# Three C products handed to GpSimd, silu of z placed earlier, and the hand-over from the scan to the residual statistics cut into token tiles

**Profiler page.** One profiled execution on the slowest core, in us unless ns is written; L12 is line 12 of the kernel. 1 busy time (PEld: TensorE's weight loads), 2 busy tenths in 40 slices (PEclk: granted clock), 3 DMA queues, 4 the chain that ended last, 5 costly groups with the idle time before them and its releaser, 6 DMA issues.

```text
span 158.7 us, 2585 instructions; the slowest of 8 cores (158.0 to 158.7 us)
## 1 busy us (share of the span) xinstructions
PE 110.6 (70%) x476; PEld 68.8 (43%) x478; DVE 133.8 (84%) x307; ACT 91.5 (58%) x219; POOL 88.2 (56%) x89
## 2 busy tenths in 40 slices
PE   5989799954910310258677686967989879999970
PEld 2443333312200100045546364756558658778960
DVE  3688859999998996999999999997699973768742
ACT  3158455678999749765767546386048823333320
POOL 4329031799999979999967699900303000110462
PEclk9999999996555555555555555697899999999997
DMA  3810029999829943000000610000000000000001
GB/s 75 232 51 2 0 91 359 310 273 318 260 82 375 302 149 155 2 0 0 2 0 0 219 45 0 4 2 2 0 0 2 0 6 0 0 4 0 0 17 51
DMA packets 4027, 13.45 MB, mean 85 GB/s; under 512 B 374, under 2 KB 1926, under 8 KB 2988
## 3 DMA queue, kind: packets, MB, share of 16 engines
q1 hardware_dynamic: 4012, 13.29, 26.0%
HBM read 12.95 MB, written 0.34 MB: 84 GB/s over the span
## 4 chain that ended last, share of the span: by engine, by line
PE 37%; DVE 21%; issue 20%; ACT 14%; POOL 3%; DVEq 1%; ACTq 1%; POOLq 0%
PE Y L707 11%; PE HT L859 6%; DVE hc L1111 6%; PE G L871 5%; DVE hs L1098 4%; ACT Y L627 4%; PE CB L871 2%; PE HT L713 2%; PE Y L829 2%; PE HT L761 2%; PE Y L713 2%; DVE db L1081 2%; ACT CB L627 1%; POOL db L480 1%; ACT G L627 1%
## 5 line engine op out<-in xcount | busy, mean ns | idle before, releaser
L707 PE MATMUL Y<-fw,hc 128*128 128x128 f32 x128 | 28.4, 370 | 14.1 <-DVE hc L1111 14.1
L500 POOL TENSOR_TENSOR db<-dtu,b_bc 128x768 f32<-128x768 f32 x16 | 28.9, 1832 | 4.8 <-DVE hs L1098 3.5
L707 PEld LDWEIGHTS Y<-fw,hc 128*128 128x128 f32 x128 | 21.4, 194 | 23.4 <-issue 22.4
L480 POOL TENSOR_TENSOR db<-dtu,b_bc 128x1024 f32<-128x1024 f32 x8 | 18.9, 2362 | 1.3 <-DVE dtu L1043 0.9
L859 PE MATMUL HT<-xn1T,w_sb 128*128 128x384 f32 (+1 forms) x64 | 16.5, 383 | 0.0
L416 POOL TENSOR_SCALAR rs_r<-mv_r 128x3 f32<-128x3 f32 (+1 forms) x2 | 0.7, 344 | 25.7 <-DVE mv_r L904 25.7
L1098 DVE TENSOR_TENSOR_SCAN hs<-HT,db 128x770 f32<-128x770 f32 x8 | 14.0, 1754 | 0.0
L1098 DVE TENSOR_TENSOR_SCAN hs<-G,db 128x770 f32<-128x770 f32 x8 | 14.0, 1750 | 0.0
L477 POOL TENSOR_TENSOR db<-dtu,b_bc 128x512 f32<-128x512 f32 x8 | 10.5, 1314 | 6.0 <-DVE dtu L1040 6.0
L664 ACT ACTIVATE hT<-HT 128x384 f32<-128x384 f32 x16 | 7.7, 489 | 10.4 <-PE HT L859 10.3
L871 PE MATMUL G<-w_sb,hT 128*128 128x128 f32 x96 | 13.0, 279 | 0.4 <-ACT hT L660 0.4
(11 more groups left out here) (185 smaller groups left out, 262.3 us busy)
## 6 DMA issues: line engine op xcount, KB each, us to landing
b_bc<-b_rows SPq DMA_DIRECT2D x6, 1024.0 KB, 8.6
b_bc<-b_rows SPq DMA_DIRECT2D x4, 512.0 KB, 4.4
w_sb<-w SPq DMA_DIRECT2D x2, 1024.0 KB, 18.6
rw<-rest_w SPq DMA_DIRECT2D x1, 513.5 KB, 6.2
dtu<-c_rows SPq DMA_DIRECT2D x1, 512.0 KB, 3.9
u_own<-c_rows SPq DMA_DIRECT2D x1, 512.0 KB, 4.8
fw<-first_w SPq DMA_DIRECT2D x1, 327.0 KB, 3.9
xt<-x_before SPq DMA_DIRECT2D x1, 256.0 KB, 2.6
```

Source lines behind the costliest of these rows:

```text
L480: last = gp.tensor_tensor(halves(big(db, s)), halves(dtu[BEFORE][:, :]), b_bc[:, s * T:(s + 1) * T].unsqueeze(1).to_broadcast([P, H, T]), ...
L500: gp.tensor_tensor(halves(flat_db(n))[:, :, 1:], of_sub(dtu[OWN], j), part(b_bc[:, s * T:(s + 1) * T], j).unsqueeze(1).to_broadcast([P, H, ...
L707: return mm(dst, src, first("ident"), start=start, stop=stop, is_transpose=True)
```

**Starting point.**

| | before |
|---|---|
| time of the slowest core, 3 runs | 160.69, 161.19, 166.27 us |
| profiled execution | 160.44 us, span 158.7 us |
| busy in the span | VectorE 133.8 us (84%), TensorE 110.6 us (70%), ScalarE 91.5 us (58%), GpSimd 88.2 us (56%) |
| end of the carry stage and start of scan 0 | 64.14 us |
| product of step 15 starts | 103.54 us |
| first expert matmul | 117.20 us |
| VectorE waits for ScalarE in the last two blocks of the carry stage | 0.34 us and 0.94 us |
| silu of z on VectorE (start, length) | 105.92 us, 1.22 us |

**Reference program.**

```python
x = x + layernorm(mamba(layernorm(x)))        # x: (4, 1024, 128)
x = x + layernorm(moe(layernorm(x)))

# mamba(x), INNER = 256, D_STATE = 16
xn = x * rsqrt(mean(x**2) + 1e-6) * norm_scale
u, z = split(xn @ in_proj_w + in_proj_b)
u = silu(causal_conv4(u))
dt = clip(softplus((u @ dt_in_w + dt_in_b) @ dt_out_w + dt_out_b + dt_bias), 0.001, 0.1)
b, c = tanh(u @ b_proj_w + b_proj_b), tanh(u @ c_proj_w + c_proj_b)
h_t = exp(dt_t * a) * h_(t-1) + dt_t * u_t * b_t       # for 256 channels x 16 states
y_t = sum over states of h_t * c_t, + u_t * d
return x + (y * silu(z)) @ out_proj_w + out_proj_b

# moe(x): 8 experts of width 256, top 2 of the softmax, weights normalised
return sum_e combine[e] * (relu(x @ W1[e]) @ W2[e])
```

**Patch.** Five things are changed together. (1) The C products of steps 3, 7 and 11 are made by GpSimd instead of VectorE; C of those three states comes by DMA into the buffer `trow`, and GpSimd issues each such product just before its input product of five steps later. (2) `silu_z` moves from step 17 on VectorE to block 13 of the carry stage, with its two tanh on ScalarE from steps 4 and 6 to blocks 12 and 13; `mid_c` moves from block 13 to 14. (3) `transpose_y`, `times_z`, `project_out` and `add_x0` with its statistics signal and wait for each tile of 128 tokens, and every tile has a PSUM bank of its own. (4) TensorE spreads C of step n + 1 before it adds the product of step n - 1; steps 16 to 18 also take C from PSUM (`OPEN = 3`) and keep their decays in PSUM. (5) The table `WHEN` places most pieces of the first part one or so steps earlier, and `take_y` ahead of the decays of step 18.

```diff
+    POOL_C = (3, 7, 11)
+    OPEN = 3
...
-    c_rows = nc.dram_tensor("c_rows", (states, SUB[1]), F32, kind="Internal").ap()
+    c_rows = nc.dram_tensor("c_rows", (states, T), F32, kind="Internal").ap()
...
+        c_own = [trow[:, q * SUB[0]:(q + 1) * SUB[0]] for q in range(len(POOL_C))]
...
         CHAIN = Y[:, 0:T]
+        Y_TILES = [CHAIN, GB, GA[:, 0:T]]
...
                 return [HT, G][n % 2][:, 0:RUN[0]]
+            if n < states + OPEN:
+                return half(HT, n % 2)[:, 0:RUN[1]]
             return slot(decay_last, n - states, states, RUN[1])
...
+        def on_vector(n):
+            return n + 1 - sum(m <= n for m in POOL_C)
+        def wait_product(engine, n):
+            if n in POOL_C:
+                engine.wait_ge(hc_pool, POOL_C.index(n) + 1)
+            else:
+                engine.wait_ge(hc_done, on_vector(n))
+        def buffer_summed(n):
+            return n - HC + 1 + (n - HC + states - SKIP_AT) // states
...
-            if n < states:
-                return CB[n % 2][:, 0:SUB[0]]
+            if n < states + OPEN:
+                return CB[n % 2][:, 0:SUB[n // states]]
             q, at = divmod((n - states) * SUB[1], W)
...
-        def yT_of(j, h):
-            if H * SUB[j] <= T:
-                return CHAIN[:, h * SUB[j]:(h + 1) * SUB[j]]
-            return [CHAIN, GB][h][:, 0:SUB[j]]
+        def yT_of(t):
+            return Y_TILES[t][:, 0:inner]
+        def projected(t):
+            return Y_TILES[t][:, inner:inner + d_model]
...
+        EXPERTS_LAST = [17.02] + [17.4 + 0.2 * e for e in range(1, n_exp)]
         WHEN = {
-            "take_y": (0, 16.05), "transpose_y": (1, 16.2), "times_z": (1.5, 16.2), "project_out": (2, 16.4),
-            "add_x0": (3, 16.4), "rstd_r": (3.5, 16.4), "add_x": (4, 16.6), "look_y": (8, 16.65), "rstd_y": (8.5, 16.65),
-            "silu_z": (1, LAST + 1), "keep_clock": (3, 4), "complete": (17.15, 17.9),
-            "transpose_x1": (5, 16.58), "take_xn1T": (5, 16.58), "gate": (6.5, 16.7), "rank": (10, 17), "exp_logits": (12, 16.72),
-            "weigh": (13, 17.15),
-            "expert_in": list(zip((6, 7.5, 10.5, 13.5, 15.5, 16.25, 16.55, 16.75), (17.4 + 0.2 * e for e in range(n_exp)))),
-            "relu": list(zip((6, 7.5, 10.5, 13.5, 15.5, 16.25, 16.55, 16.75), (17.4 + 0.2 * e for e in range(n_exp)))),
-            "expert_out": list(zip((9, 12, 15, 16.05, 16.5, 16.6, 17.05, 17.2), (17.7 + 0.2 * e for e in range(n_exp)))),
-            "mix": list(zip((14.5, 16.1, 16.3, 16.5, 16.7, 17.1, 17.25, 17.3), (17.7 + 0.2 * e for e in range(n_exp)))),
+            "take_y": (-2, 16.05), "transpose_y": (1, 16.2), "times_z": (1.2, 16.2), "project_out": (2, 16.4),
+            "add_x0": (2.2, 16.4), "rstd_r": (3, 16.4), "add_x": (4.2, 16.6), "look_y": (7, 16.65), "rstd_y": (7.5, 16.65),
+            "keep_clock": (2.5, 3.5), "complete": (17.15, 17.9),
+            "transpose_x1": (4.5, 16.58), "take_xn1T": (4.5, 16.58), "gate": (5.5, 16.7), "rank": (9, 17), "exp_logits": (9.5, 16.72),
+            "weigh": (12, 17.15),
+            "expert_in": list(zip((5, 6.2, 8.8, 10.8, 13.2, 15.6, 16.25, 16.55), EXPERTS_LAST)),
+            "relu": list(zip((5, 6.2, 8.8, 10.8, 13.2, 15.6, 16.25, 16.55), EXPERTS_LAST)),
+            "expert_out": list(zip((7.6, 9.6, 12.2, 14.6, 16.05, 16.5, 16.6, 17.05), (17.7 + 0.2 * e for e in range(n_exp)))),
+            "mix": list(zip((14.5, 15.5, 16.1, 16.3, 16.5, 16.7, 17.1, 17.3), (17.7 + 0.2 * e for e in range(n_exp)))),
             "stats_o": (17.35, 20), "rstd_o": (17.4, 20), "finish": (17.5, 20)}
...
-            sp.dma_start(c_rows, bcT[OWN][C_AT:C_AT + states, AT[1]:T]).then_inc(c_stored, 16)
+            sp.dma_start(c_rows, bcT[OWN][C_AT:C_AT + states, :]).then_inc(c_stored, 16)
             sp.wait_ge(c_stored, 16)
+            sp.wait_ge(u_done, 2 * H - 1)
+            for q, s in enumerate(POOL_C):
+                sp.dma_start(c_own[q], c_rows[s:s + 1, 0:SUB[0]].to_broadcast([P, SUB[0]])).then_inc(c_own_spread, 16)
             sp.wait_ge(ud_ready, H)
             for q in range(H):
-                sp.dma_start(c_last[q][:, :], c_rows[q * states // H:(q + 1) * states // H, :].rearrange("(a s) t -> a (s t)", a=1)
-                             .to_broadcast([P, W])).then_inc(c_spread, 16)
+                sp.dma_start(c_last[q][:, :].rearrange("p (s t) -> p s t", s=states // H), c_rows[q * states // H:(q + 1) * states // H, AT[1]:T].rearrange("(a s) t -> a s t", a=1)
+                             .to_broadcast([P, states // H, SUB[1]])).then_inc(c_spread, 16)
...
                       (*WHEN["rstd_o"], lambda j: rstd("o", j, ST[j])), (*WHEN["finish"], finish)]
+            def times_c(n):
+                pool.wait_ge(scan_done, n + 1)
+                pool.wait_ge(c_own_spread, 16 * len(POOL_C))
+                if n >= HC:
+                    pool.wait_ge(ysum_done, buffer_summed(n))
+                gp.tensor_tensor(halves(product(n)), halves(flat_hs(n))[:, :, 1:],
+                                 c_own[POOL_C.index(n)].unsqueeze(1).to_broadcast([P, H, SUB[0]]), ALU.mult).then_inc(hc_pool, 1)
             for n in range(STEPS):
                 j, s = divmod(n, states)
+                if n - SLOTS in POOL_C:
+                    times_c(n - SLOTS)
                 pool.wait_ge(b_loaded(s), 32)
...
                           (7, lambda: exp_dt(OWN, 0)), (7, lambda: exp_dt(OWN, 1)),
-                          (9, lambda: squares_dt(OWN, 0)), (9, lambda: squares_dt(OWN, 1)), (13, mid_c),
-                          (12, lambda: z_half(0)), (13, lambda: z_half(1))]
+                          (9, lambda: squares_dt(OWN, 0)), (9, lambda: squares_dt(OWN, 1)), (14, mid_c),
+                          (12, lambda: z_half(0)), (12, lambda: z_tanh(0)), (13, lambda: z_half(1)), (13, lambda: z_tanh(1))]
...
                 j, s = divmod(n, states)
-                if n < 2:
+                if n % states < 2:
...
             pieces = [(-11 + 2 * h, LAST + 1, lambda j, h=h: skip_u(h)) for h in range(H)]
-            pieces += [(-15 + 2 * h, LAST + 1, lambda j, h=h: z_tanh(h)) for h in range(H)]
             pieces += [(*WHEN["take_y"], take_y), (*WHEN["take_xn1T"], take_xn1T), (*WHEN["exp_logits"], exp_logits)]
...
                     act.wait_ge(share_done, shares_under(n))
-                if 2 <= n < states:
+                if 2 <= n < states + OPEN:
                     act.wait_ge(scan_done, n - 1)
                     act.wait_ge(db_vector, len(VECTOR_HALF))
-                if n == states:
+                if n == states + OPEN:
                     act.wait_ge(last_open, 1)
...
+            def keep_clock_in_chain(j):
+                pe.wait_ge(scan_done, states + 2)
+                keep_clock(KEEP[j], half(HT, 1))
...
                 if n >= 2:
-                    pe.wait_ge(hc_done, n - 1)
+                    pe.wait_ge(hc_done, on_vector(n - 2))
                 else:
...
                 j, s = divmod(n, states)
-                pe.wait_ge(hc_done, n + 1)
+                wait_product(pe, n)
                 if s == 0 and j:
...
                     for h in range(H):
-                        yT = transpose(tile(yT_of(j, h), t), ysb[j][:, t * inner + h * P:t * inner + (h + 1) * P])
-                yT.then_inc(yT_done, 1)
+                        yT = transpose(tile(yT_of(t), h), ysb[j][:, t * inner + h * P:t * inner + (h + 1) * P])
+                    yT.then_inc(yT_done, 1)
             def project_out(j):
-                pe.wait_ge(g_ready, j + 1)
                 for t in range(ST[j]):
+                    pe.wait_ge(g_ready, tiles_to(j) + t + 1)
                     for h in range(H):
-                        last = mm(tile(CHAIN, t), tile(g[j][:, h * SUB[j]:(h + 1) * SUB[j]], t), rest("wout", h * P, P),
+                        last = mm(projected(t), tile(g[j][:, h * SUB[j]:(h + 1) * SUB[j]], t), rest("wout", h * P, P),
                                   start=h == 0, stop=h == H - 1)
-                last.then_inc(proj_done, 1)
+                    last.then_inc(proj_done, 1)
...
             pieces = [(*WHEN["transpose_y"], transpose_y), (*WHEN["project_out"], project_out),
-                      (*WHEN["keep_clock"], lambda j: keep_clock(KEEP[j], half(HT, 0))),
+                      (*WHEN["keep_clock"], keep_clock_in_chain),
                       (*WHEN["transpose_x1"], transpose_x1), (*WHEN["gate"], gate)]
...
                 j, s = divmod(n, states)
-                if not j:
+                if n == 0:
                     spread_c(n)
                     run(pieces, s, s + 1)
+                if n + 1 < states + OPEN and n + 1 not in POOL_C:
+                    spread_c(n + 1)
                 if n:
...
                 last.then_inc(bn[kind], 1)
+                aggregate(kind, i, n)
+            def aggregate(kind, i, n):
                 dve.wait_ge(bn[kind], i + 1)
...
```

(41 more changed lines are left out.)

**After the run.** New time over old: 0.9637, so faster.

Before: 161.28 us, median of 4 runs (160.69 to 166.27). After: 155.56 us, median of 4 runs (154.58 to 161.93). The ratio is 0.9637, with a 95% interval from 0.9565 to 0.9708: the change makes the kernel 3.6% faster, 5.7 us by these medians. In each kernel one of the four runs was disturbed (one half of the chip at a lower TensorE clock) and the ratio leaves it out, and as nearly all runs of the experiments were disturbed too, those are read on the four cores of the other half.

The account below looks back on a forecast made before the run. VectorE was taken to set the pace of the first part's steps. Products 2.5 us plus hand-over 1.8 us give 4.3 us; 85% is 3.7 us, less 0.3 us for silu of z, 3.4 us off 160.9 us: 157.5 us, range 155.6 to 159.9 us.

Parts of the forecast that it names:

- a sooner start is passed on only in part: After the hand-over, with TensorE and VectorE nearly full: 85% of a 4.3 us sooner experts' start counts, 3.7 us.
- Products on GpSimd: First part's steps: three C products leave VectorE, 0.85 us each, 2.5 us in all, and the scans should not notice.
- Hand-over by tiles: From last product to statistics: z products, residual and statistics hide behind the twelve projection passes, saving 1.8 us.
- Silu of z: Carry stage: its 1.22 us on VectorE meets 1.28 us of waits for ScalarE, so it is charged 0.3 us.
- The way to the other side: First part and carry stage: three late GpSimd products become waits, silu of z costs 1.2 us; ends near 161.5 us.

**Why the prediction was wrong.**

I forecast 157.5 us with a range from 155.6 to 159.9 us, 3.4 us less than before; measured are 155.56 us, 5.7 us less and 0.04 us below the range. The direction was right and the size too small, nearly all of it by one step.

**The main cause of what was measured.** Three parts of the change shortened the kernel, the first most. Three C products no longer stand between VectorE's scans: with all products put back on VectorE the first part's steps took 39.40 us instead of 36.82 us, which is 2.6 us. The hand-over runs by token tiles: with the waits for whole parts put back it took 8.83 us instead of 7.37 us, which is 1.5 us, of which 0.34 us are lost again in a wait. And the expert and router pieces stand at other places in TensorE's order: with those entries of the table alone in the kernel before, the stretch from the first expert on fell from 39.98 to 38.26 us, and with them alone put back in the changed kernel it rose from 38.15 to 39.74 us, while the 0.2 us that they gain ahead of it came and went with them. Of the 6.1 us on the median core, 4.3 us were gained ahead of the first expert matmul and reached the end whole, and 1.8 us behind it.

**The step that failed: "a sooner start is passed on only in part", 85% of it, with no term for the table.** I read 7.25 busy us in 8 on TensorE as an engine so full that a sooner start would be lost in part to the second part's scans. But the 0.75 us missing in that window were a wait for VectorE with ready expert passes standing behind it in TensorE's order, and the table that says where they stand is in the diff. I gave those lines no term. In the changed kernel TensorE is busy 8.00 of 8 us, its gaps from the first expert on fall from 2.37 to 0.55 us, and the stretch shrinks by 1.8 us where I had charged 0.6 us for what is not passed on. The share was wrong by itself, too: with the old entries put back in the changed kernel, the stretch took 39.74 us, no more than the 39.98 us before, though the experts started some 4 us sooner.

**Products on GpSimd: right, a little small.** I took 0.85 us for each of three, 2.5 us; put back, they cost 2.6 us, or 0.86 us each. The stretch from the first scan to the last product fell by 2.8 us on the median core. That the scans would not notice held on six of eight cores; on two the scan three steps on waited 0.4 to 0.5 us, not for GpSimd's speed (its product takes 1.68 us) but for C by DMA. What I misread is the room on GpSimd: the idle 0.70 us that I took for every step stands before only five of its sixteen input products, 3.5 us in all, and three products of 1.7 us took more. Before, it ended its inputs of the second part 0.4 to 0.6 us ahead of VectorE's product of step 15; now it ends them 4.9 us after it. The scans do not feel that, since the inputs run ahead of them; silu of z would have (below).

**Hand-over by tiles: right in mechanism, too large.** I took 1.8 us, and it fell by 1.1 us on the median core. I had read it from the one core of eight on which the twelve projection passes ran at half clock, 2.67 us; the others needed 1.57 us, so there was less to hide behind. The overlap alone is worth 1.5 us (8.83 us with the waits for whole parts put back, 7.37 us without). The rest of the miss is 0.34 us of waiting ahead of the aggregated statistics, gone when all products are back on VectorE and foreseen by nothing in my sum; its cause stays open. That the sum ahead of the experts comes out is luck: I summed 4.3 us, less 0.3 us for silu of z, and 4.3 us were measured, 0.7 us less than I took here, 0.3 us more in the first part's steps, and some 0.7 us in two places where I had counted none or a loss.

**Silu of z: charged 0.3 us in the carry stage, measured none.** The first scan starts at 64.34 us instead of 64.58 us on the median core, a difference within the spread of the cores. The waits for ScalarE, 1.28 us, did take it in: it lasts 1.73 us there, but the product behind it falls from 1.80 to 1.21 us. What I did not see is why it had to go. With silu of z alone put back into step 17 of the changed kernel it took 3.0 to 3.25 us instead of 1.22 us, because the three products delay GpSimd's inputs of the second part into that moment, and the hand-over grew from 7.37 to 9.75 us and more. The Trainium skill, page "SBUF — State Buffer", section "Who interferes with whom", says that a VectorE instruction with two SBUF inputs contends with a GpSimd instruction that reads SBUF, and one with at most one such input, outside certain fast modes, does not. The traces agree: silu of z has two SBUF inputs and goes from 1.22 us to as much as 3.25 us; the C product, whose C lies in PSUM, takes 0.93 us with GpSimd busy beside it.

**The way to the other side** (three late products, all paid back in waits, 161.5 us) did not occur: VectorE waited once, 0.4 and 0.5 us on two of the eight cores.

**What to carry to other kernels.**

Where two streams of work share an in-order queue, a window that is 90% busy can still lose time to order: look whether a wait in it has ready work standing behind it, and give every line of a placement table a term in the sum. Before a duration from one core carries a term, compare it with the other cores and with the granted clock of that microsecond. Work given to GpSimd also delays the work that GpSimd does next, and whatever on VectorE reads two SBUF operands at that moment pays for it: move both together, or check what they will meet.

**What the runs showed of the hardware.**

- A scalar_tensor_tensor of 128x1024 float32 with both operands in SBUF took 1.22 us alone, 1.73 us when a GpSimd operation ran beside its first 0.65 us, and 3.00 to 3.25 us when a row of GpSimd products ran beside its first 2.1 to 2.3 us. So it lost 0.5 us to 0.65 us of overlap and 1.8 to 2.0 us to 2.1 to 2.3 us of it, most of the overlap each time, while GpSimd's own products kept starting 0.68 us apart, as they do without it.
- A clock that falls late is dear. In the kernel with whole-part waits, two of four cores, TensorE busy 1.68 of 3 us just before, dropped from full clock (1.00, 2.4 GHz) to half (0.51 and 0.53, 1.2 GHz) for the 6 us in which the experts began, and took 41.5 us instead of 38.15 us from there to the end: 3.3 us, more than any single part of the change.
- C of three states, 192 KB each, was broadcast by three DMAs that the eight cores of the changed kernel issued between 62.6 and 66.2 us. The last of the three landed between 73.7 and 76.6 us, where the first use stood at 75.4 to 76.4 us, and as late as 78.2 us on one core of the kernel with silu of z put back. A DMA issued some 10 us ahead of its use was still the wait that ended last on two of eight cores.
